# Sixteen unread products ahead of the first scores, and repeated turned scores in the last turn

## The diff under test

Before the scores of head 0 of sequence 0, thus once in each of the three packed attentions, TensorE issues 16 products of 128 rows by 512 columns from the query weights into `bank[4]`; nothing reads them. They come ahead of the wait for the packed queries and keys. In the last turn (`n == B - 1`) each of the two products of a turned score is issued twice into the same place.

```diff
+                def rouse(count):
+
+                    for _ in range(count):
+                        mm(bank[4][:, :], wqs16[:, 0, 0, 0:P], wqs16[:, 0, :, :], start=True, stop=True)
+
                 def scores(n, h):
                     i = n * NH + h
+                    if i == 0:
+                        rouse(16)
                     if h == 0:
                         pe.wait_ge(m[f"kl{n % 3}"], ...)
...
                     for t in range(T):
-                        ins = mm(bank[2 + h % 2][:, t * S:(t + 1) * S], k[rows, r, t * P:(t + 1) * P], q[rows, r, :],
-                                 start=True, stop=True)
+                        for _ in range(2 if n == B - 1 else 1):
+                            ins = mm(bank[2 + h % 2][:, t * S:(t + 1) * S], k[rows, r, t * P:(t + 1) * P], q[rows, r, :],
+                                     start=True, stop=True)
                     ins.then_inc(m["st"], 1)
```

## The computation

```python
# l1x, and l3x alike with biases, a clip and an output projection
q = (x @ Wq.T).reshape(B, N, 16, 16).transpose(0, 2, 1, 3)
attn = einsum('bhnd,bhmd->bhnm', q * 0.25, k)
attn = where(pad_mask[:, None, :, None], attn, -1e9)
out = einsum('bhnm,bhmd->bhnd', softmax(attn), v)
# l3f: keys and queries from the same tokens, two key masks
logits = einsum('bqhd,bkhd->bhqk', q * 0.25, k)
x_pos, x_neg = masked_attn(pos), masked_attn(~pos)
out = where(pos, x_pos, x_neg) @ W_proj + b_proj
# between them
x = x + tanh(g) * part(layernorm(x), ...)
```

## The kernel as it stood

| | before |
|---|---|
| median of three runs | 2398.75 us |
| profiled execution, its own time | 2390.24 us |
| its span in the profile | 2388.5 us |
| mean granted clock of TensorE | 0.862 |
| TensorE products busy | 1914.8 us (80%) |
| VectorE busy | 1368.4 us (57%) |
| ScalarE busy | 802.8 us (34%) |
| chain that ended last: TensorE, VectorE | 52%, 12% |
| scores (L2156) | 768 products, 201.2 us |
| turned scores (L2173) | 768 products, 198.0 us |

### One profiled run, no edit

One profiled execution on the slowest core, in us unless ns is written; L12 is line 12 of the kernel. 1 busy time (PEld: TensorE's weight loads), 2 busy tenths in 40 slices (PEclk: granted clock), 3 DMA queues, 4 the chain that ended last, 5 costly groups with the idle time before them and its releaser, 6 DMA issues.

```text
span 2388.5 us, 33280 instructions
## 1 busy us (share of the span) xinstructions
PE 1914.8 (80%) x11976; PEld 1495.5 (63%) x11976; DVE 1368.4 (57%) x2894; ACT 802.8 (34%) x1761; POOL 779.7 (33%) x694
## 2 busy tenths in 40 slices
PE   3589699833999999859999997399967988448997
PEld 2467566432777777657887886278855555335664
DVE  2434478551554444367777764555536898445773
ACT  1122156400222211145555552013312455122553
POOL 3110111064354444266666655604542200100000
PEclk8789789656999999979999997699975697776998
DMA  4280456123333332221111110115628442023441
GB/s 130 85 280 0 56 81 89 22 88 110 110 119 111 111 110 93 90 78 39 35 31 35 26 51 35 66 56 171 191 76 108 79 62 29 0 30 56 68 74 37
DMA packets 125310, 186.26 MB, mean 78 GB/s; under 512 B 11940, under 2 KB 106212, under 8 KB 122532
## 3 DMA queue, kind: packets, MB, share of 16 engines
q1 hardware_dynamic: 96212, 136.75, 25.1%
q0 software_dynamic: 8448, 26.52, 3.7%
q10 hardware_dynamic: 20496, 20.97, 2.6%
HBM read 89.26 MB, written 47.19 MB: 57 GB/s over the span
## 4 chain that ended last, share of the span: by engine, by line
PE 52%; issue 18%; DVE 12%; POOL 8%; DMA 5%; ACT 3%; SPq 1%; another core or an unknown queue 0%; DVEq 0%; POOLq 0%; ACTq 0%
PE bank L1875 10%; PE bank L1876 8%; PE bank L1877 8%; PE bank L2156 6%; PE bank L2188 4%; POOL ewl L795 3%; DMA ew<-in_we 3%; PE bank L2008 2%; PE bank L2025 2%; DVE nmf L1167 2%; PE bank L2051 2%; PE bank L2036 1%; PE bank L2173 1%; POOL ewh L793 1%; PE bank L2223 1%
## 5 line engine op out<-in xcount | busy, mean ns | idle before, releaser
L1167 DVE TENSOR_REDUCE nmf<-bank 128x2 f32<-128x512 f32 x384 | 259.9, 687 | 115.3 <-PE bank L2156 111.5
L1748 ACT ACTIVATE pT<-bank 128x512 f32<-128x512 f32 x384 | 224.4, 597 | 249.3 <-PE bank L2173 246.8
L1430 DVE TENSOR_TENSOR bank<-sil,bank 128x512 f32<-128x512 f32 x136 | 94.8, 697 | 304.7 <-ACT sil L1803 279.9
L1875 PE MATMUL bank<-split,ewl 128*128 128x512 f32 x514 | 212.3, 413 | 40.6 <-DVE split L1433 24.9
L2156 PE MATMUL bank<-kpack,qpack 48*128 48x256 f32 (+1 forms) x768 | 201.2, 369 | 50.9 <-DVE nmf L1167 26.5
L1876 PE MATMUL bank<-split,ewh 128*128 128x512 f32 (+1 forms) x578 | 228.9, 396 | 0.0
L1877 PE MATMUL bank<-split,ewh 128*128 128x512 f32 (+1 forms) x578 | 227.6, 394 | 0.0
L2156 PEld LDWEIGHTS bank<-kpack,qpack 48*128 48x128 f32 (+1 forms) x768 | 127.9, 221 | 131.0 <-issue 62.3
L795 POOL TENSOR_TENSOR ewl<-ew,ewh 128x1536 fp32r<-128x1536 f32 (+1 forms) x47 | 206.0, 4384 | 3.8
L2173 PE MATMUL bank<-qpack,kpack 50*128 50x256 f32 (+1 forms) x768 | 198.0, 359 | 9.8 <-ACT pT L1748 9.7
L793 POOL CAST ewh<-ew 128x1536 fp32r<-128x1536 f32 (+1 forms) x47 | 85.2, 1814 | 346.3 <-DMA ew<-in_we 335.6
(11 more groups left out here) (432 smaller groups left out, 4635.5 us busy)
## 6 DMA issues: line engine op xcount, KB each, us to landing
ew<-in_we SPq DMA_DIRECT2D x32, 768.0 KB, 7.7
ew<-in_we SPq DMA_DIRECT2D x15, 1408.0 KB, 6.1
rows_by_expert<-zeros ACTq DMA_DIRECT2D x1, 20480.0 KB, 62.9
kpack<-khl SPq DMA_DIRECT2D x144, 128.0 KB, 4.0
qpack<-qhl SPq DMA_DIRECT2D x144, 128.0 KB
arena<-rows_by_expert SPq DMA_DIRECT2D x23, 512.0 KB, 4.1
rows_by_expert<-arena SPq DMA_DIRECT2D x38, 256.0 KB, 5.4
split<-split SPq DMA_DIRECT2D x64, 128.0 KB, 2.4
```

Source lines behind the costliest of these rows:

```text
L1167: V.tensor_reduce(nmf[:, c, :, j, r], bank[s.banks[i % len(s.banks)]][:, :] .rearrange("p (t k) -> p t k", t=T), AXX, ALU.max, negate=True ...
L1748: A(pT16[i % 8][:, :], bank[2 + h % 2][:, :], ACT.Exp, scale=s.qscale).then_inc(m["e"], 1)
L1875: mm(out_, al, bh, start=start, stop=False)
```

## On the chip

Run time stayed within half a per cent, up by 0.44%.

The change makes the kernel slower: 2407.7 us (39 runs) against 2397.1 us (39 runs), a ratio of 1.0044 with a 95% interval of 1.0030 to 1.0057, thus 10.6 us. Single executions of one and the same kernel differ by more than that (2387.39 to 2407.93 us before, 2393.15 to 2424.67 us after). The profiled executions are 2390.24 us before and 2406.02 us after; a few us between two single traces are therefore read only where the changed code stands, and what a change is worth comes from the timed runs.

The account below looks back on a forecast made before the run. TensorE at half clock was taken to set the pace at both ends of the packed attentions, with VectorE bounding the gain. Minus 12 us at the starts and plus 6 in the last turns gave minus 6, 2393 us, range 2376 to 2412.

Parts of the forecast that it names:

- 12 us of gain at the starts: Starts of the three packed attentions: clock raised by unread products saves 4 us for each attention, minus 12 us.
- 6 us of loss in the last turns: Last turns: second pair of turned scores stands on the path, net plus 2 us for each attention, plus 6.
- 16 products in an unbroken run raise the clock: Ahead of the first scores: the unbroken run was expected to have the clock up when the scores begin.
- they fit in the wait for the packed queries: Unread products, about 6.8 us at half clock, fit in two transfer waits and overrun the first by at most 2 us.
- the third of the possible saving: Attention starts: full clock could save some 11 us over 30 us; a good third counted, 4 us each.
- the gaps in which the scores wait for VectorE's maxima: Attention starts: with a faster TensorE the scores wait for VectorE, and the clock may fall again there.
- the whole time of a pair: Last turns: a pair takes 0.79 us at half clock, 0.50 at full; 16 are 12.6 or 8 us.
- idle time and a better clock: Last turns: repeats partly fill idle time; a lasting clock shortens closing values and projections, net plus 2 us each.
- the named way to slower: Clock stays at half in two attentions' last turns, about 25 us more; starts give back under 10: some 2414 us.

## Looking back

### Why the prediction was wrong

The main cause: making the turned scores (the scores made once more with keys on the partitions, for the exponential) of the last turns twice puts products on the path, and there was little idle time to hide them in. With these repeats alone the kernel took 2410.3 us against 2396.4 us before, a ratio of 1.0063 (1.0036 to 1.0089), and with the turned scores made three times it lost 26.3 us in place of 13.9. The unread products ahead of the first scores, alone, are worth 0.9968 (0.9942 to 0.9994), about 5 us; the change as a whole ends at 1.0044, 10.6 us slower.

- **The sign of the sum.** The prediction added 12 us of gain at the starts to 6 us of loss in the last turns and came to 6 us faster, 2393 us, in a range of 2376 to 2412 us that holds the measured 2407.7 us. Both terms have the right sign. They measured about 5 us of gain and about 14 us of loss, and that turns the sum over. The loss of 6 us lies outside what the timed runs allow (8.6 to 21.3 us). The gain of 12 us doesn't, for the interval goes from 1.4 to 13.9 us; against it stand the traces, in which the first turns of the changed kernel are 1.3, 0.0 and 0.2 us shorter than before.

- **The clock goes up, but the first turn doesn't keep it.** That 16 products in an unbroken run raise the clock, and that they fit in the wait for the packed queries, was right: in the trace after, the granted clock goes to 1.00 by 286 us, where it stayed at 0.50 before, and TensorE still waits 1.10, 3.84 and 3.85 us for the transfer when they are done. The step that failed is the third of the possible saving that was counted for each attention, 4 us. From the first score to the first turned score the three attentions took 20.9, 23.3 and 27.5 us before and 19.6, 23.3 and 27.3 us after: the clock is at 0.50 again 3 us after the first score in the first of them, when the first score comes in the second, and 1 us after it in the third. The prediction had named the gaps in which the scores wait for VectorE's maxima as a danger and then paid too little for it; it hadn't counted what was left of the wait for the transfer, 3.84 and 3.85 us, as such a gap. How little the first turn itself holds the clock is shown by the unread products put behind that wait, straight ahead of the scores: the clock was back at 0.50 after some 8, 6 and 8 us in place of 3, 0 and 1, still within the first turn; the three stretches became 17.9, 21.1 and 23.8 us, and with some 5.5 us of unread products on the path each time the kernel was slower (1.0042, interval 1.0014 to 1.0069). The Trainium skill, page "TensorE: Matmul & The Clock Gate", section "What's actually happening", says that the throttled clock is the default and that activity releases it. The trace agrees as to the unread run, 0.50 before it and 1.00 at its end; yet before the change TensorE was busy in the first attention for all of 304 to 320 us, 16.00 of 16, and the clock stayed at 0.50. The same page, section "A second HAM failure mode: psum-queue depth-cycling", tells of a kernel in which TensorE pauses briefly between groups of products so often that the clock goes up and down. The windows of the first attention would fit that: TensorE was busy for 1.45 of the 2 us ahead of the fall at 292 us, with a wait of 0.55 us for VectorE's maxima among them. No run took these pauses away, so that they make the clock fall is not shown.

- **What a repeat costs.** The prediction priced a repeat at the whole time of a pair, 0.79 us at half clock and 0.50 at full, and then let idle time and a better clock pay back nearly all of it, down to 2 us for each attention. This is the other step that failed: the price was too high and the credit much too high. In the chain of the last turn, the turned scores behind an exponential take 0.79 us made once, 1.22 made twice and 1.65 made three times at half clock, and 0.50 and 0.74 us at full clock: a repeat is 0.43 or 0.24 us for a head, 6.9 or 3.8 us for 16 heads. The 0.79 us run from the start of the first product to the end of the last; a further pair adds only two distances of 0.21 us, the ones from which the prediction had worked out its unread products. In the first attention, at 0.50 in the last turn in all these traces, 4.7 us of the 6.9 reached the end: 21.7 us made once, 26.4 in the changed kernel, 31.1 made three times. TensorE set the pace there and had little idle time to give: it was idle for 3.2 of 24 us around that turn made once, 2.7 of 28 made twice and 1.0 of 34 made three times. The idle time was mostly waits for the exponential, 0.61 us each in the chain, and the exponential in turn waits for the last of the repeated products, so that the first repeat left most of it as it was.

- **The repeats don't hold the clock.** That was the credit on the other side, and the named way to slower, in which the clock stays at half in the last turns in spite of the repeats, is what happened in the first attention: 0.50 from 448 to 476 us after the change as from 450 to 474 us before. In the third attention the clock of the profiled run fell with the repeats at about 2367 us, and the last turn took 23.6 us in place of 17.5; with the repeats alone another run kept 1.00 there and took 19.1. With three products each the clock of the second attention's last turn went from 1.00 to 0.50 while TensorE was busy for 5.66 of 6 us; in the third it stayed at 1.00, as it did in a run with no repeats. So a last turn that is at full clock throughout costs 2.6 to 2.7 us more with the scores made twice (15.8 and 18.5 us in the second attention, 16.5 and 19.1 in the third, from the runs with the unread products alone and with the repeats alone). In the trace after, the first attention's cost 4.7 us more and the third's 6.1, where the clock fell on the way; the second's cost 0.3 us less, since there the trace before, not the one after, was at 0.50 for a part of it.

Another cause to think of is a lower clock in the kernel as a whole. For the change it is none: the mean granted clock of its runs was 0.864, of those before 0.861. With the repeats alone it was 0.858, so some of the 13.9 us there may lie in the clock outside the last turns; the runs don't separate it.

What stays open: where the gain of the unread products alone, 4.9 us, comes from. In the first attention the first turn is 1.5 us shorter with them (19.4 against 20.9 us, the same 20.9 in all traces without them). In the third it was 25.1 us with them alone, but also 25.4 without them, so that is no proof. The mean granted clock of these runs was 0.867 against 0.861, but no trace shows where, for the profiled run with them (2391.52 us) was no faster than the one before (2390.24 us). The rest is below what a single trace can place: the parts between the first and the second packed attention, which the change touches only at their end, in the wait for the transfer, took from 1334.5 us before (1806.4 - 471.9) to 1342.9 us with the unread products alone (1819.1 - 476.2).

### What to carry to other kernels

Work that nothing reads was free here where its engine waited for something from outside, a transfer. Between two links of a chain in which the next engine waits for its last instruction it cost most of its step (4.7 of 6.9 us in the first attention), so before counting on idle time to take it up, add up how much there is in that stretch: here about 3 us in 24. Raising the clock ahead of a stretch pays only as far as the stretch itself keeps it up, so look first at what the clock does when that stretch begins at full clock. Price extra products by the distance between the starts of neighbours, not by the time of a pair that stands alone.

### What the runs showed of the hardware

A TensorE that the records call busy throughout is not always at full clock. In the kernel before, a mix of projections, scores on 48 rows and, from 312 us on, turned scores kept TensorE busy in the first attention for 16.00 of 16 us while the granted clock stayed at 0.50 (length; TensorE, its weight loads, VectorE, ScalarE and GpSimd busy; granted clock, DMA share, GB/s):

```profile
304.00:320.00 16.00, 16.00 (x70) 12.67 (x70) 9.45 (x24) 4.32 (x8) 1.30 (x2) 0.50 0.25 51
```

In the last turn of this attention with the turned scores made three times it was busy for 33.05 of 34 us at 0.50. The 16 products of 128 rows and 512 columns took 4.5 us behind a run of projections, and the clock went from 0.50 to 1.00 during them; so it did where the same products came behind a wait of 4.70 us and took 5.5 us. And a further pair of turned scores adds less than a pair takes from start to end: 0.43 us where that is 0.79 (half clock), 0.24 where it is 0.50 (full clock).
